# Loading x transposed from batch 4 on, and splitting the output sums between ScalarE and GpSimd

**Profiler page.** How to read it: one execution, slowest core, us unless ns; L and a number is a source line. 1 busy time by engine, 2 the same in 40 slices (tenths; PEclk the granted TensorE clock), 3 DMA queues, 4 the chain that set the end, 5 groups by cost and what they waited for, 6 DMA issues and landing times.

```text
span 415.0 us, 12941 instructions
## 1 busy us (share of the span) xinstructions
PE 397.9 (96%) x4330; PEld 344.5 (83%) x4330; DVE 376.1 (91%) x889; ACT 333.2 (80%) x691; POOL 273.9 (66%) x429
## 2 busy tenths in 40 slices
PE   8898899999999999999999999999999999998993
PEld 4566799888988898888988999888988999886772
DVE  6968989999999999999999999999999999987677
ACT  2468888888888888888888888888888888888841
POOL 5684788888886666776666666776666666733311
PEclk9999999999999999999999999999999999999999
DMA  8676678887676656666766466666666556554001
GB/s 273 191 163 158 164 165 213 213 213 191 164 185 160 145 129 159 166 167 150 173 147 144 102 162 165 168 168 164 159 145 144 143 134 152 143 142 99 28 28 51
DMA packets 131938, 63.59 MB, mean 153 GB/s; under 512 B 39808, under 2 KB 131296, under 8 KB 131872
## 3 DMA queue, kind: packets, MB, share of 16 engines
q1 hardware_dynamic: 130576, 61.08, 59.5%
q10 hardware_dynamic: 1296, 1.68, 1.2%
HBM read 35.04 MB, written 24.81 MB: 144 GB/s over the span
## 4 chain that ended last, share of the span: by engine, by line
PE 87%; DVE 6%; issue 2%; ACT 2%; POOL 2%; DMA 1%; DVEq 0%; POOLq 0%; ACTq 0%
PE M L1143 20%; PE M L1155 13%; PE psO L1102 12%; PE M L1134 10%; PE psS L1083 9%; PE psA L1114 8%; PE M L1191 6%; PE M L1185 2%; PE psA L1127 2%; PE psA L1128 2%; PE psA L1121 2%; DVE nm L871 1%; DMA X<-in_x 1%; DVE st L879 1%; ACT ph L582 1%
## 5 line engine op out<-in xcount | busy, mean ns | idle before, releaser
L862 DVE TENSOR_TENSOR pl<-psS,ph 128x512 f16<-128x512 f32 x192 | 120.9, 643 | 19.2 <-ACT psS L584 17.7
L582 ACT ACTIVATE ph<-psS,sscale 128x512 f16<-128x512 f32 x192 | 123.8, 645 | 2.4 <-PE psS L1083 2.3
L584 ACT ACTIVATE psS<-psS,sscale 128x512 f32<-128x512 f32 x192 | 118.5, 617 | 0.0
L871 DVE TENSOR_REDUCE nm<-psA 128x8 f32<-128x616 f32 x126 | 97.8, 776 | 4.6 <-PE psA L1114 3.7
L499 POOL TENSOR_TENSOR kbd<-kth,headmask 128x616 f16<-128x616 f16 x64 | 76.6, 1218 | 2.7 <-ACT kth L569 2.5
L1102 PE MATMUL psO<-vh,ph 128*128 128x34 f16 (+1 forms) x704 | 73.2, 178 | 1.7 <-DVE pl L862 1.6
L1102 PE MATMUL psO<-vh,pl 128*128 128x34 f16 (+1 forms) x704 | 72.7, 177 | 0.0
L1102 PE MATMUL psO<-vl,ph 128*128 128x34 f16 (+1 forms) x704 | 72.6, 177 | 0.0
L481 POOL TENSOR_TENSOR vm<-vf,vmask 128x336 f32<-128x336 f32 x32 | 24.3, 759 | 70.9 <-ACT vf L606 70.5
L1102 PEld LDWEIGHTS psO<-vh,ph 128*128 128x128 f16 x704 | 61.0, 96 | 5.8 <-DVE pl L862 2.6
L1083 PE MATMUL psS<-qst,kst 128*128 128x256 f16 x352 | 63.9, 271 | 0.0
(11 more groups left out here) (139 smaller groups left out, 806.5 us busy)
## 6 DMA issues: line engine op xcount, KB each, us to landing
qst<-qt_scratch SPq DMA_DIRECT2D x32, 288.0 KB, 3.5
X<-in_x SPq DMA_DIRECT2D x32, 256.0 KB, 4.5
qt_scratch<-qh SPq DMA_DIRECT2D x64, 128.0 KB, 2.4
out<-ost SPq DMA_DIRECT2D x32, 256.0 KB, 3.1
qst<-qt_scratch SPq DMA_DIRECT2D x32, 240.0 KB, 4.4
qt_scratch<-ql SPq DMA_DIRECT2D x32, 128.0 KB, 2.6
zc<-in_zz SPq DMA_DIRECT2D x32, 90.0 KB, 4.2
qst<-mh SPq DMA_DIRECT2D x32, 88.0 KB, 2.7
```

Of the source, the lines that this page charges most:

```text
L582: nc.scalar.activation(ph[:, e, 0:n, :], src, ACT.Exp, scale=sscale[:, 0:1])
L584: nc.scalar.activation(src, src, ACT.Exp, scale=sscale[:, 0:1]).then_inc(ph_ready, 1)
L862: nc.vector.tensor_tensor(pl[:, e, 0:n, :], psS[e][:, 0:n * S].rearrange("p (n q) -> p n q", n=n), ph[:, e, 0:n, :], ALU.subtract).then_in ...
L871: nc.vector.tensor_reduce(nm[:, t, 8 * h:8 * h + 8].rearrange("p (g h) -> p g h", g=2), src, AX.X, ALU.max, negate=True).then_inc(max_read ...
```

**Timings so far.**

| what | value |
|---|---|
| time, median of 3 | 419.54 us (419.18 to 420.04) |
| the profiled execution, its own time | 416.78 us |
| its span in the trace | 415.0 us |
| TensorE matmul busy | 397.9 us (96%) |
| VectorE busy | 376.1 us (91%) |
| ScalarE busy | 333.2 us (80%) |
| GpSimd busy | 273.9 us (66%) |
| mean DMA traffic | 153 GB/s, 63.59 MB |

**Reference program.**

```python
def _layernorm(x): ...                      # over the last axis, eps 1e-5
x = x + xattn(_layernorm(x), ctx, Wq, Wkv, Wo)   # softmax(Q K^T / 4) V, then Wo
h = _layernorm(x)
x = x + square(relu(h @ Ws1)) @ Ws2 + out_routed  # out_routed uses trunc(prob)
```

**Patch.** From batch 4 on x is also loaded from a second, transposed copy in HBM (`xt`, laid out on the host) into one of three buffers. The row scales go to a small HBM scratch and come back broadcast over all partitions; GpSimd multiplies the two straight into `xnT`. The transposes into M1 and the copy on ScalarE remain for batches 0 to 3 only. The rows of x are still loaded, for the statistics and the residual; the statistics now run five batches ahead (`w`).

In the loop ScalarE scales the second product into `ost` in two activations per batch, and GpSimd adds X to it; VectorE forms these sums only for the last three batches. The sum after attention overwrites X, so `yb` and its copy on GpSimd are gone. Outputs are stored a step later from four buffers. The first step is written out ahead of the loop; in it and in the loop the order of the work on TensorE, VectorE, ScalarE and SyncE is new, and extra semaphore increments ahead of instructions (`stand_alone`) are dropped. The diff, cut to its core (without the steps' openings, the start-up and the end):

```diff
+FIRST_XT = 4
...
+            def load_xt(b):
+                sp.dma_start(xT[:, b.k % 3, :, :], xt_d[:, b.k, :, :]).then_inc(xt_in[b.k % 3], DMA)
+
+            def store_scales(b):
+                sp.wait_ge(rs_ready, b.at(1, 1) - FIRST_XT)
+                if b.k >= FIRST_XT + 2:
+                    sp.wait_ge(rs_in[b.par], scales_of(b) - DMA)
+                sp.dma_start(rs_d[b.par].rearrange("(p t) -> p t", p=P), rs1[:, b.par, :]).then_inc(rs_stored[b.par], DMA)
+
+            def load_scales(b):
+                sp.wait_ge(rs_stored[b.par], scales_of(b))
+                if b.k >= FIRST_XT + 2:
+                    sp.wait_ge(xnT_ready, (b - 2).at(1, 1))
+                sp.dma_start(rsb[:, b.par, :], rs_d[b.par:b.par + 1, :].to_broadcast([P, S])).then_inc(rs_in[b.par], DMA)
...
             def store_output(g):
                 sp.wait_ge(out_ready, g.at(2, 2))
-                stand_alone(sp)
+                if (g - 2).exists:
+                    sp.wait_ge(out_stored[g.par], (g - 2).at2(DMA))
                 sp.dma_start(out_t[:, bass.ds(g.index(), 1)].rearrange("p n j d -> p (n j) d"),
-                             ost[:, g.par, :, :]).then_inc(out_stored[g.par], DMA)
+                             ost[:, g.k % 4, :, :]).then_inc(out_stored[g.par], DMA)
...
+                if (g - 1).exists:
+                    store_output(g - 1)
+                if l.exists:
+                    load_scales(l)
+                if (w - 1).exists:
+                    store_scales(w - 1)
...
+                if w.exists:
+                    sp.wait_ge(xnT_ready, (w - 3).at(1, 1))
+                    load_xt(w)
...
+            def row_scales(b):
+
+                pool.wait_ge(stats1, b.at(2, 2))
+                pool.wait_ge(scale1, (b - 1).at(2, 2))
+                nc.gpsimd.tensor_scalar(ve1[:, :], mv1[:, b.par, :, 1], EPS, 1.0, ALU.add, ALU.mult).then_inc(scale1, 1)
+                pool.wait_ge(scale1, b.at(2, 1))
+                if b.k >= FIRST_XT + 2:
+                    pool.wait_ge(rs_stored[b.par], scales_of(b) - DMA)
+                nc.gpsimd.tensor_tensor(rs1[:, b.par, :], ve1[:, :], mhalf[:, :], ALU.pow).then_inc(scale1, 1)
+                pool.wait_ge(scale1, b.at(2, 2))
+                pool.sem_inc(rs_ready, 1)
+
+            def scale_transposed(b):
+                pool.wait_ge(xt_in[b.k % 3], ((b.k - FIRST_XT) // 3 + 1) * DMA)
+                pool.wait_ge(rs_in[b.par], scales_of(b))
+                pool.wait_ge(q_done, (b - 1).at(1, 1))
+                halves = lambda t: t.rearrange("p k (t q) -> p k t q", t=2)
+                nc.gpsimd.tensor_tensor(halves(xnT[:, :, :]), halves(xT[:, b.k % 3, :, :]),
+                                        rsb[:, b.par, :].rearrange("p (q t) -> p t q", t=2).unsqueeze(1).to_broadcast([P, 2, 2, P]),
+                                        ALU.mult).then_inc(xnT_ready, 1)
...
-            def keep_y(f):
-                pool.wait_ge(y_ready, f.at(1, 1))
-                stand_alone(pool)
-                nc.gpsimd.tensor_copy(X[:, bass.ds(f.index() * 2, 2), :], yb[:, f.k % 4, :, :]).then_inc(y_kept, 1)
+            def outputs_added(g):
+                pool.wait_ge(outs_scaled, g.at(2, 2))
+                nc.gpsimd.tensor_tensor(ost[:, g.k % 4, :, :], ost[:, g.k % 4, :, :], X[:, g.index() * 2:g.index() * 2 + 2, :],
+                                        ALU.add).then_inc(out_ready, 2)
...
+            def step(w, l, a, m, c, d, f, g):
+                if l.exists:
+                    diagonal_keys(l)
+                if w.exists:
+                    row_scales(w)
                 if f.exists:
                     scale_y(f)
                 if l.exists:
-                    diagonal_keys(l)
-                    scale_x(l)
-                if f.exists:
-                    keep_y(f)
+                    scale_transposed(l)
                 if m.exists:
                     split_v(m)
-                if isinstance(c.i, int) and c.k < LATE:
+                if g.exists:
+                    outputs_added(g)
...
+            def outputs_scaled(g):
+                act.wait_ge(ffn_done, g.at(1, 1))
+                if (g - 4).exists:
+                    act.wait_ge(out_stored[g.par], (g - 4).at2(DMA))
+                act.wait_ge(scale2, g.at(3, 3))
+                for j in range(2):
+                    nc.scalar.activation(ost[:, g.k % 4, j, :], M0[:, j * D:(j + 1) * D], ACT.Copy,
+                                         scale=rsq[:, g.index() * 2 + j:g.index() * 2 + j + 1]).then_inc(outs_scaled, 1)
...
+            def step(w, l, a, m, c, d, f, g):
+                if c.exists:
                     exps(c, 0)
-                if c.exists:
                     exps(c, 1)
                 if a.exists:
                     q_high(a)
+                if d.exists:
+                    outputs_copied(d, M0)
+                if c.exists:
+                    exps(c, 2)
                 if m.exists:
                     maxima_copied(m)
-                if d.exists:
-                    outputs_copied(d, M0)
-                if opening(c):
-                    later_keys(EARLY)
-                if c.exists:
-                    exps(c, 2)
+                if g.exists:
+                    outputs_scaled(g)
+                if c.exists:
                     exps(c, 3)
-                if opening(c):
-                    later_keys(EARLY + 1)
+                    exps(c, 4)
...
-                nc.vector.tensor_tensor(yb[:, d.k % 4, :, :], bank[:, 0:2 * D].rearrange("p (j c) -> p j c", j=2),
+                nc.vector.tensor_tensor(X[:, bass.ds(d.index() * 2, 2), :], bank[:, 0:2 * D].rearrange("p (j c) -> p j c", j=2),
...
-                if g.exists:
-                    output_sums(g)
...
+            def step(w, l, a, m, c, d, f, g):
+                if c.exists:
+                    scores(c, 0)
+                    scores(c, 1)
                 if m.exists:
                     if c.exists:
                         pe.wait_ge(v_copied, c.at(1, 1))
@@ -1261,89 +1385,79 @@
                         pe.wait_ge(logits_ready, g.at(1, 1))
                     elif m.exists:
                         pe.wait_ge(ql_ready, m.at(1, 1))
-                    if opening(d):
-                        pe.wait_ge(centred, 1)
-                    x_transposed(a)
-                if c.exists and not opening(c):
-                    scores(c, 0)
-                if g.exists:
-                    second_product(g)
+                    queries(a)
                 if m.exists:
                     pe.wait_ge(max_ready, m.at(4, 3))
                     maxima_scores(m, 3)
-                if c.exists and not opening(c):
-                    scores(c, 1)
-                if a.exists:
-                    queries(a)
+                if d.exists:
+                    if g.exists:
+                        pe.wait_ge(hT_ready, g.at(1, 1))
+                    elif f.exists:
+                        pe.wait_ge(y_ready, f.at(1, 1))
+                    if opening(d):
+
+                        pe.wait_ge(k32_ready, 2 * LATE)
+                    outputs_transposed(d, M0)
+                if c.exists:
+                    scores(c, 2)
+                    values(c, 0)
                 if m.exists:
                     maxima_transposed(m)
-                if opening(c):
-                    key_products(EARLY)
-                if opening(d):
-
-                    pe.wait_ge(k32_ready, 2 * LATE)
-                if d.exists:
-                    if g.exists:
-                        pe.wait_ge(out_ready, g.at(2, 2))
-                    elif f.exists:
-                        pe.wait_ge(y_ready, f.at(1, 1))
-                    outputs_transposed(d, M0)
-                if c.exists:
-                    values(c, 0)
-                    scores(c, 2)
+                if g.exists:
+                    if d.exists:
+                        pe.wait_ge(onT_ready, d.at(1, 1))
+                    else:
+                        pe.wait_ge(hT_ready, g.at(1, 1))
+                    second_product(g)
+                if c.exists:
+                    values(c, 1)
                     scores(c, 3)
-                if opening(c):
-                    key_products(EARLY + 1)
-                if c.exists:
-                    values(c, 1)
-                if a.exists:
-                    if m.exists:
-                        pe.wait_ge(mh_ready, m.at(1, 1))
-                    maxima_scores(a, 0)
-                if opening(c):
-                    pe.wait_ge(ql_ready, a.at(1, 1))
-                    pe.wait_ge(const2_in, 3 * DMA)
-                    column_means(w1r, F + NE)
-                if d.exists:
-                    attention(d, M0)
                 if f.exists:
                     if a.exists:
                         pe.wait_ge(ql_ready, a.at(1, 1))
                     else:
                         pe.wait_ge(logits_ready, g.at(1, 1))
                     y_transposed(f)
```

(140 more changed lines are left out.)

144 lines of the change are left out of this document (56 added, 88 removed).

**After the run.** Run time went up by 7.4%.

The kernel became slower: 454.58 us (447.26 to 458.20) against 419.36 us (418.50 to 420.04), a ratio of 1.074 with a 95% interval of 1.064 to 1.085. The profiled execution is the slowest of the four, 458.20 us with a span of 456.4 us (before: 416.78 and 415.0).

The account below looks back on a forecast made before the run. The prediction took TensorE's matmul stream to bound the steady steps. From 419.5 us it took 12.0 us for the transposes removed over 28 steps and added 1 us for loads at the start: 408.5 us, 8 times in 10 between 404.0 and 414.0.

Parts of the forecast that it names:

- TensorE sets the pace at 11.66 us a step, and no engine follows more slowly: Steady steps: TensorE's matmuls fill all 11.66 us, so shortening its stream shortens the step until the next engine binds.
- are asked for a step or more ahead: DMA in the steady steps: loads of xt and scales add traffic to a 0.62 share, but are requested early.
- No term for the small store: Added transfers: the prediction counted only the loads of xt and scales, about 1 us at the start.
- The transposes cost 0.43 us a step, so 11.23 us remain: TensorE's stream, batches 4 to 31: dropping the transposes of x saves 0.43 us a step, 12.0 us over 28 steps.
- has 3 us of room: GpSimd in a step, busy 7.94 us: it swaps one product for another and a copy for a sum.
- ScalarE comes out level with TensorE at 11.24 us: ScalarE in a step: busy time and waits of 11.51 us, less 1.07, plus 0.80 for two copies, make 11.24.
- the sum: ScalarE's step reckoning: busy 10.07 plus waits 0.47, 0.41 and 0.56, less 1.07, plus 0.80, gives 11.24 us.
- The strongest way to a slower kernel: ScalarE waits 0.56 us for the second product: step 11.80 us, kernel 423.5 us; slower by over 0.2% had chance 0.07.

**Why the prediction was wrong.**

It forecast 408.5 us (404.0 to 414.0), and the kernel took 454.58 us. The main cause: the row scales go through HBM, by a store of 128 pieces of 8 bytes, packed into 1 KB, and a broadcast load, and both stand in SyncE's queue ahead of the queries and the row maxima, which the next batch's scores need (in `qst`). The maxima then land after these scores could start; TensorE waits 33.0 us for them, and after the longest waits it runs at a lower clock for a while (it is busy 405.9 us, against 394.3 us for the same matmuls without the trip). Without the trip of the scales the changed kernel took 414.59 us; with the packed store alone 427.68 and with the load alone 417.52; with the packed store issued by ScalarE and the load kept 420.12; and with the store's pieces set 512 bytes apart 415.17, where the load read rows that were no longer rewritten.

- *TensorE sets the pace at 11.66 us a step, and no engine follows more slowly.* Right for the engines in the steady part: without the trip TensorE is busy 200.00 of 200 us there, VectorE 181.78, ScalarE 180.04, GpSimd 153.03.
- *The added loads of `xt` and of the scales "are asked for a step or more ahead".* This step failed. It holds for `xt`, but the scales are asked for in the step in which GpSimd multiplies with them; GpSimd waits 7.5 us for them in all, which doesn't reach TensorE. What reaches it is the other side: the step asked whether the new transfers would come in time for their own readers, and looked at a mean DMA share of 0.62. It didn't ask what stands behind them in the same queue. The maxima had no step of room: they are issued in the middle of a step (207.42 us in the trace before, with scores at 213.06) and land in a median of 2.7 us, so 213.06 - 207.42 - 2.7 = 2.9 us of delay use up the room. After the change the scores of one batch started 7.3 us after the maxima were asked for.
- *No term for the small store.* The prediction spoke of the loads alone and left the 1 KB store out. The size of a transfer didn't say its price: with the 1 KB stores the main queue's packets took 1.4 us more for each (their time spread over the 16 engines), with 256 KB of xt about 1.0. The Trainium skill, page "DMA: Bandwidth & Descriptors", section "Specifications", puts the smallest transfer at line rate at 512 B, with a read-modify-write below. By size alone the spread pieces should then be as dear as the packed ones, and the trace doesn't agree: they cost nothing that can be seen (415.17 us). If pieces that lie together were read, changed and written one after the other, both runs would fit, but no run here shows what goes on in the memory.
- *The transposes cost 0.43 us a step, so 11.23 us remain.* The mechanism was right and the size was not: undisturbed steps take 11.44 us, 0.22 less than 11.66. Two rows of the kernel without the trip of the scales show such a step, the first scores of two batches in a row:

```profile
213.09 0.60 PE L1166 MATMUL psS<-qst,kst 128*128 128x256 f16 x4
```

```profile
224.53 0.60 PE L1166 MATMUL psS<-qst,kst 128*128 128x256 f16 x4
```

  The other half went into the new order on TensorE. In its new place the second product takes 405 ns a matmul in the mean against 380, and the first half of the value projection 354 against 312; with four and two of them a step that is 4 x 25 + 2 x 42 = 184 ns, most of the 0.21 us. That the neighbours in the stream make these matmuls longer is read from the means, not tested.
- *GpSimd "has 3 us of room".* Right for the steady step only. In steps in which GpSimd also splits keys, it is busy 11.09 of 11.98 us without the trip (109.08 to 121.06 us), with no wait but 0.26 us for a result of its own, and TensorE waits 0.3 us for its `xnT`: there GpSimd holds the step. Two such steps in a row (97.10 to 121.06 us) took 11.98 us each, where steps in that stretch took 11.66 before. These steps and 28 x 0.21 = 5.9 us make up, roughly, the 6.1 us by which the kernel without the trip (414.59 us) misses 408.5.
- *ScalarE comes out level with TensorE at 11.24 us.* The two scaled copies took 0.81 us where 0.80 was reckoned. The waits for `qh` and `ynT`, which the sum kept, nearly went away in the new order (3.6 and 3.3 us in the whole kernel without the trip, against 14.0 and 19.6 before), so ScalarE had more room than that.
- *The strongest way to a slower kernel, ScalarE waiting for the second product (423.5 us), didn't occur.* The scaled copies have no wait ahead of them in the trace. The loss came from a side that the forecast had closed with one sentence.

What stays open: the packed store alone cost 13.1 us, the load alone 2.9, both 40.0. In the packets' time of the main queue they add nearly: 40.0 us with the store, 22.0 with the load, 345.0 - 276.2 = 68.8 with both. So the jump in the kernel's time looks like a threshold, for a delay within the maxima's room is free and beyond it is not, as xt also shows (0.4 us without the trip, 15.9 with it); this is argued, not tested. In the changed kernel the load also reads a row that was just stored and the next store goes to the neighbouring row, while with pieces of 512 bytes, or set 512 bytes apart, it reads a row that is never rewritten. That reading a fresh row is dear by itself is unlikely: with the packed store on ScalarE's queue the load still does so, and the main queue's packets took 292.0 us against 298.2 with the load alone. Nor is it shown why ScalarE's queue helps so much. The Trainium skill, page "DMA: Bandwidth & Descriptors", section "Queues, rings and completion order", says that SyncE and ScalarE each own a ring on every DMA engine, that each ring is consumed in order, and that an engine goes round the rings packet by packet; by that what is slow in one ring holds up what stands behind it there, and another ring goes on, and 420.12 against 454.58 us agrees. But ScalarE also issued the store at another time of the step.

**What to carry to other kernels.**

Before a transfer is added to a queue, look at what is issued behind it and how much room that has until it is read: the room of the maxima here was 2.9 us, and TensorE's waits came from there. Moving the new transfers behind the maxima is no cure by itself: then the scales came late, and the kernel took 466.01 us. Don't price a transfer by its bytes or by the mean DMA share; a row of two values for each partition, stored packed, was dearer here than 64 KB in pieces of 512 bytes. Two ways are worth a test, since each took most of the loss away: a queue on which nothing urgent waits (420.12 us, a complete kernel, but no faster than the one before: ratio 1.004), or pieces set apart in HBM (415.17 us). The second is half a kernel so far, as its load didn't read the pieces that were set apart, and what such a load costs wasn't measured.

**What the runs showed of the hardware.**

Stores of 128 pieces of 8 bytes into one KB of HBM lengthened the time of the main queue's packets, spread over the 16 DMA engines, by 1.4 us each (40.0 us over 28 stores, without the load); the same pieces 512 bytes apart, and even pieces of 512 bytes, added nothing that could be told from the load beside them (295.9 and 300.0 us in the queue, against 298.2 with the load alone). On ScalarE's queue the packed store's own packets took about 2 us in all 27 stores (that queue's share went from 1.2% of 456.4 us to 1.8% of 418.9), which points to what stands behind the store as the place of most of its price.

TensorE kept its clock of 1.00 through a wait of 1.59 us for the maxima (at 118.01 us in the kernel after), and came back at 0.50 from one of 4.57 us.
